# A graph kernel on one core: the key batch of the edge windows made in three pieces at steps 28, 30 and 32 of a chunk instead of in one at step 43

## Chip, cores and metric

One Trainium2 chip, one of its cores. The metric is the time of one execution in microseconds (us) on the device. Engines are named as the profile names them: PE (TensorE matmul), PEld (its weight load), DVE (VectorE), ACT (ScalarE), POOL (GpSimd), SP (SyncE, here the issuer of most transfers).

## What is computed

Two pre-normed graph layers over 6250 nodes with 256 features and 200000 edges, sorted by destination:

```python
h = jnp.maximum(_layernorm(x, axis=-1), 0.0)
# first layer: attention over the edges into each node
h = h @ Wv + bv;  q = h @ wq + bq;  k = h @ wk + bk
e = q[src] + k[dst]
c = jnp.where(e > 0, e, 0.2 * e)
ex = jnp.exp(c - segment_max(c, dst)[dst])
x = x + segment_sum(h[src] * (ex / segment_sum(ex, dst)[dst])[:, None], dst)
# second layer: degree-scaled messages, two 256x256 products, leaky relu, row norm
```

## The kernel before

Nodes are cut into 49 blocks of 128. The first layer doesn't gather rows: for each block of destinations it counts how many edges come from each source node, as a matrix `Cr` of 49 x 128 counts per destination, and multiplies dense weights by it. Destinations are worked in **chunks** of three blocks (`CB = 3`; 16 chunks of three and one of one, numbered here from 0), and each chunk is a loop of 49 **steps**, one for each block `u` of sources. Each engine has its own program, written out by hand in a fixed order, and semaphores tie them. At step `u` of chunk `c`:

- DVE makes `exponents(c, u + 4)` (L1373, tile `tl`, a ring of `NT = 8` tiles), then `weights(c, u)` (L1379: the exponentials times the counts). These two take the loop from step to step; the rest is added at set steps.
- ACT makes `exps(c, u + 4)` (L1572), then what is due, then `degrees(c, u)` (L1581 and its accumulator read).
- PE makes `sums(c, u)` (L1752): for each of the three blocks one product of `tl` by `hv`, in two matmul records. It waits for `w_made`, that is for `weights(c, u)`.

Woven into chunk `c` is the making of the counts for chunk `c + 1`: at the steps of `OH_AT` (0, 3, 6, 9, 13, 16, 19, 22, 26, 29, 32, 36) DVE makes a pair of one-hot tiles `ohl`, `ohk` (L1358, L1361) from the keys `keyv`; one and two steps later PE multiplies them (`build`, L1744) and ACT copies the two banks to `Cr` (`copy_bank`, L1565). At step 39 the last of three `levels` (L1772) is run on PE, at 42 DVE reads it (`maxima`, L1386 to L1395), at 41 PE turns the result into rows (`rows_of`, L1781), which ACT copies to `K1` and `K2` (L1587, L1589) at 43, and with those DVE starts the exponents of chunk `c + 1` at its step 45.

The **keys** of the edges come in seven batches of four groups of 128 windows (the last batch has one group). A batch is used up by about 2.7 chunks. Batch 0 is made ahead of the loop; batches 1 to 6 are made in chunks 0, 3, 6, 8, 11 and 14:

```python
        def key_batches(c):
            return [k for k in range(1, NKB) if 8 * k // 3 - 2 == c]
```

The path of a batch: POOL fetches sources and destinations with indirect transfers (L1205) into `wsrc` and `wdst`, as soon as the batch before is made; DVE runs `window_keys` (L1285 to L1292: eight instructions, most of which wait for the one before by `own`) behind step 43; PE turns it with eight transposes (`turn_keys`, L1723) at step 45 into the bank `rx`, which `rows_of` uses also; ACT copies it to `keyv` (`copy_keys`, L1550) at step 47.

Of the kernel before, what the change touches and what calls it, by code (L numbers as in the profile page):

```python
# [35 lines left out]
PRESENT_AT = 42  # L36
AHEAD = 3
ROWS_AT = 41
KEYS_AT = 43
UPC = (13, 12, 12, 12)  # L40
NPC = len(UPC)
UAT = (0, 13, 25, 37)
# [22 lines left out]
def gnn(nc, x, src, dst, Wv, bv, wq, bq, wk, bk, W1, W2, b1, out):  # L65
# [18 lines left out]
    with ctx:  # L84
# [1133 lines left out]
        def _(dve):  # L1218
# [3 lines left out]
            def own(ins):  # L1222
                n_own[0] += 1
                ins.then_inc(S["v_own"], 1)
                dve.wait_ge(S["v_own"], n_own[0])
# [51 lines left out]
                    dve.wait_ge(S["proj"], u + 1)  # L1277
                    V.tensor_tensor(hv[:, u, :], acc[u % 4][:, 0:D + 2], bias_a[:], ALU.add).then_inc(S["hv_made"], 1)

            def window_keys(k):  # L1280
                js, n = batch_j(k), len(batch_j(k))
                dve.wait_ge(S["win_in"], 16 * 2 * (KJ * k + n))
                if k:
                    dve.wait_ge(S["wkT"], k)
                own(V.tensor_scalar(w_hi[:, 0:n, :], wsrc[:, 0:n, :], 7, None, ALU.logical_shift_right))  # L1285
                own(V.scalar_tensor_tensor(out=w_lk[:, 0:n, 0, :], in0=w_hi[:, 0:n, :], scalar=-float(W),
                                           in1=wsrc[:, 0:n, :], op0=ALU.mult, op1=ALU.add))
                for i, j in enumerate(js):
                    last = V.tensor_scalar(wdst[:, i, :].bitcast(f32), wdst[:, i, :], n2g[:, j:j + 1], float(NK), ALU.add, ALU.mult)
                own(last)  # L1290
                own(V.tensor_tensor(wdst[:, 0:n, :].bitcast(f32), wdst[:, 0:n, :].bitcast(f32), w_hi[:, 0:n, :], ALU.add))
                V.tensor_scalar(w_lk[:, 0:n, 1, :], wdst[:, 0:n, :].bitcast(f32), -1.0, float(KW), ALU.max, ALU.min) \  # L1292
                    .then_inc(S["wkey_made"], 1)

            stats(0)
            norms(0)
# [27 lines left out]
            own(V.tensor_copy(io_lo[:], slot[:].unsqueeze(2).to_broadcast([W, W, 2])))  # L1324
            own(V.tensor_copy(io_key[:], io_ki[:]))
            rows_out(32, 36)
            window_keys(0)
            rows_out(36, NK)
            dve.wait_ge(S["hv_made"], NK)
            own(V.tensor_copy(qk[:], hv[:, :, D:D + 2]))  # L1330
# [112 lines left out]
            with dve.If(RD > 0):  # L1443
                own(V.tensor_scalar(lim[:, 1:2], lim[:, 1:2], -1.0, None, ALU.mult))
                V.tensor_scalar(lev[:], slot[:, 0:LV], lim[:, 3:4], lim[:, 1:2], ALU.mult, ALU.add)
                V.tensor_scalar(q8[:], qk[:, :, 0], 0.8, None, ALU.mult)
                V.tensor_scalar(q2[:], qk[:, :, 0], 0.2, None, ALU.mult)
                own(V.tensor_scalar(kq[:], qk[:, :, 1], lim[:, 1:2], None, ALU.add))
                own(V.tensor_tensor(steps[:], lev[:].unsqueeze(1).to_broadcast([W, NK, LV]),
                                    qk[:, :, 0:1].to_broadcast([W, NK, LV]), ALU.is_le))  # L1450
                for i in range(CB * BB):
                    one_hots(i // BB, i % BB)
                maxima(0)
                dve.wait_ge(Z["kr_made"], 2)
                for u in range(LA):
                    exponents(0, u)
                for c in range(NCH):
                    more = c + 1 < NCH
                    for u in range(NK):
                        if u + LA == NK and more:  # L1460
                            dve.wait_ge(Z["kr_made"], 2 * (c + 2))
                        if u + LA < NK:
                            exponents(c, u + LA)
                        elif more:
                            exponents(c + 1, u + LA - NK)
                        weights(c, u)
                        if u == FINISH_AT and c:
                            finish(c - 1)
                        if c and u in (FINISH_AT + 2, FINISH_AT + 4, FINISH_AT + 6):
                            measure(CB * (c - 1) + (u - FINISH_AT) // 2 - 1)  # L1470
                        if more:
                            for i in range(BB * len(chunk(c + 1))):
                                if OH_AT[i] == u:
                                    one_hots(CB * (c + 1) + i // BB, i % BB)
                            if u == PRESENT_AT:
                                maxima(c + 1)
                        if u == KEYS_AT:
                            for k in key_batches(c):
                                window_keys(k)
                finish(NCH - 1)  # L1480
                for b in chunk(NCH - 1):
                    measure(b)
                dve.wait_ge(Z["bn_made"], NK)
                for b in range(NK):
                    last = V.bn_aggr(v_mv[:, b, :], v_stats[:, b, :])
                own(last)
                own(V.tensor_scalar(v_filled[:], v_den[:], 1e-30, None, ALU.is_gt))
                dve.wait_ge(Z["deg_made_d"], NK * NCH)
                own(V.tensor_reduce(v_deg[:], deg_p[:], AX.X, ALU.add))
                V.tensor_scalar(v_deg[:], v_deg[:], 1.0, None, ALU.max).then_inc(Z["sod_in"], 1)  # L1490
                V.tensor_scalar(v_var[:].unsqueeze(2), v_mv[:, :, 1:2], 1e-5, None, ALU.add).then_inc(Z["sod_in"], 1)
                dve.wait_ge(Z["sod_out"], 2)
                own(V.reciprocal(v_rso[:], v_sod[:]))
                own(V.reciprocal(v_rstd1[:], v_rstd[:]))
                own(V.scalar_tensor_tensor(out=v_nmr1[:].unsqueeze(2), in0=v_mv[:, :, 0:1], scalar=-1.0,
                                           in1=v_rstd1[:].unsqueeze(2), op0=ALU.mult, op1=ALU.mult))
                own(V.tensor_tensor(v_rstd[:], v_rstd1[:], v_rso[:], ALU.mult))
                V.tensor_tensor(v_nmr[:], v_nmr1[:], v_rso[:], ALU.mult).then_inc(Z["rs_made_d"], 1)
                for n in range(NK // FB):
                    us = slice(n * FB, n * FB + FB)  # L1500
                    dve.wait_ge(Z["a_made"], FB + (FB + 1) * n + 1)
                    V.tensor_tensor(halves[:, us, D:2 * D], f_in[n % 2][:], halves[:, us, 0:D].bitcast(f32),
                                    ALU.subtract).then_inc(Z["c_made"], 1)
                combine(0)
                for b in range(1, NK):
                    combine(b)
                    embed(b - 1)
                embed(NK - 1)
# [4 lines left out]
        def _(act):  # L1513
# [77 lines left out]
            with act.If(RD > 0):  # L1591
# [5 lines left out]
                for c in range(NCH):  # L1597
                    more = c + 1 < NCH
                    for u in range(NK):
                        if u + LA < NK:  # L1600
                            exps(c, u + LA)
                        elif more:
                            exps(c + 1, u + LA - NK)
                        if u == ROWS_AT + 2 and more:
                            key_rows(c + 1)
                        if u == KEYS_AT + 4:
                            for k in key_batches(c):
                                copy_keys(k)
                        if more:
                            for i in range(BB * len(chunk(c + 1))):  # L1610
                                for half in range(2):
                                    if OH_AT[i] + 1 + half == u:
                                        m = CB * (c + 1) * BANKS + BANK_G * i + 2 * half
                                        copy_bank(m)
                                        copy_bank(m + 1)
                        degrees(c, u)
# [62 lines left out]
        def _(pe):  # L1679
# [35 lines left out]
            def turn_keys(k, c=0):  # L1715
                pe.wait_ge(S["wkey_made"], k + 1)
                if k == 0:
                    pe.wait_ge(S["hv_made"], NK)
                else:
                    pe.wait_ge(Z["kr_made"], 2 * (c + 2))  # L1720
                for n in range(len(batch_j(k))):
                    for a in range(2):
                        last = TE.transpose(rx[:].bitcast(bf16)[:, (2 * n + a) * W:(2 * n + a + 1) * W], w_lk[:, n, a, :],  # L1723
                                            ident_b[:])
                last.then_inc(S["wkT"], 1)
# [48 lines left out]

            def rows_of(c):
                if c:
                    pe.wait_ge(S["keys_made"], max([1] + [k + 1 for e in range(c - 1) for k in key_batches(e)]))
                for a, bank in ((0, rx), (1, mx)):
                    pe.wait_ge(Z["mk_made"], 2 * c + a + 1)
                    for i in range(len(chunk(c))):  # L1780
# [22 lines left out]
            with pe.If(RD > 0):  # L1803
# [6 lines left out]
                for c in range(NCH):  # L1810
                    more = c + 1 < NCH
                    for u in range(NK):
                        sums(c, u)
                        if more:
# [6 lines left out]
                                    levels(b)  # L1821
                            if u == ROWS_AT:
                                rows_of(c + 1)
                        if u == KEYS_AT + 2:
                            for k in key_batches(c):
                                turn_keys(k, c)
                pe.wait_ge(Z["c_made"], 1)
# [42 lines left out]
```

## Time and profile before

| | |
|---|---|
| median of 3 runs | 2218.94 us (2217.52 to 2218.98) |
| the profiled execution: its time | 2219.68 us |
| its span | 2217.9 us |
| PE busy | 2069.3 us, 93% |
| DVE busy | 1555.8 us, 70% |
| ACT busy | 1612.5 us, 73% |
| chain that ended last | PE 76%, DVE 19%, DMA 2%, ACT 2% |

The profiled execution took 1.8 us more than its span, and 0.74 us more than the median. The first layer's loop runs from 152 to some 1496 us of the span, the second layer from 1549 us to the end. A timeline row gives the start in us from the span's start, the length, the engine, the line and the tiles; in brackets stands how long the engine was idle ahead of it and what ended that.

### The profile page before, as it was taken

What the parts mean: (1) busy time and instruction counts of PE and PEld (TensorE: products, weight loads), DVE (VectorE), ACT (ScalarE), POOL (GpSimd) and SP (SyncE); (2) the same over time, 40 slices, a digit from 0 to 9 for tenths busy, and PEclk for the clock granted to TensorE, in tenths of its full rate; (3) what the DMA queues carried; (4) which work ended last, traced back from release to release, by engine and by line L of the source; (5) the groups of instructions that cost most, each with busy time, mean ns of one, the idle gap of its engine ahead of it and who ended that gap; (6) DMA issues with size and microseconds to landing.
All of it is one profiled execution on the core that took longest, in us unless ns stands there. A gap on an engine that the chain in (4) does not pass through costs nothing.

```text
span 2217.9 us, 37020 instructions
## 1 busy us (share of the span) xinstructions
PE 2069.3 (93%) x14122; PEld 1732.2 (78%) x14122; DVE 1555.8 (70%) x3175; ACT 1612.5 (73%) x3879; POOL 106.3 (5%) x90
## 2 busy tenths in 40 slices
PE   4769999999999999999999999990999999999998
PEld 4658888888888888888888888860888888888886
DVE  7679999999999999999999999883222222222222
ACT  2559888888889889889889889887555555555553
POOL 5120200020000200200000000000000000000000
PEclk9869999999999999999999999995999999999999
DMA  6021211121111112112112112105244443334441
GB/s 176 12 105 59 83 71 62 73 81 62 74 71 76 69 72 83 61 74 88 44 76 88 52 66 88 44 12 210 97 143 146 150 136 135 135 137 144 148 146 47
DMA packets 64514, 204.96 MB, mean 92 GB/s; under 512 B 11341, under 2 KB 50587, under 8 KB 51787
## 3 DMA queue, kind: packets, MB, share of 16 engines
q1 hardware_dynamic: 59851, 195.88, 24.0%
q0 software_dynamic: 2800, 5.33, 0.9%
q10 hardware_dynamic: 1680, 1.31, 0.4%
q8 instruction: 114, 1.87, 0.4%
q14 instruction: 69, 0.57, 0.1%
HBM read 110.99 MB, written 91.51 MB: 91 GB/s over the span
## 4 chain that ended last, share of the span: by engine, by line
PE 76%; DVE 19%; DMA 2%; ACT 2%; issue 1%; DVEq 0%; SPq 0%
PE ps_a L1835 25%; PE ps_q L1752 10%; PE ps_k L1752 9%; PE ps_m L1752 9%; PE ps_a L1752 9%; DVE tl L1373 4%; DVE tl L1379 4%; PE ps_o L1799 4%; DVE ohl L1358 3%; PE ps_t L1744 3%; PE ps_h L1772 3%; PE ps_o L1744 2%; DVE ohk L1361 2%; PE ps_t L1791 1%; DMA f_in<-x1d 1%
## 5 line engine op out<-in xcount | busy, mean ns | idle before, releaser
L1835 PE MATMUL ps_a<-halves,tur 128*128 128x512 f32 x2401 | 579.5, 397 | 56.4 <-ACT tur L1635 56.4
L1835 PEld LDWEIGHTS ps_a<-halves,tur 128*128 128x128 f32 x2401 | 448.8, 189 | 150.0 <-issue 56.8
L1572 ACT ACTIVATE tl<-tl,q 128x384 f32<-128x384 f32 (+1 forms) x833 | 503.3, 605 | 34.6 <-DVE tl L1373 34.4
L1373 DVE SCALAR_TENSOR_TENSOR tl<-K,q,K 128x384 f32<-128x384 f32 (+1 forms) x833 | 494.9, 595 | 44.4 <-ACT K L1589 14.3
L1379 DVE SCALAR_TENSOR_TENSOR tl<-tl,Cr 128x384 f32<-128x384 f32 (+1 forms) x833 | 444.3, 533 | 1.7 <-ACT tl L1572 1.2
L1581 ACT ACTIVATE djunk<-Cr 128x384 bf16<-128x384 bf16 (+1 forms) x833 | 428.5, 514 | 0.1
L1752 PE MATMUL ps_q<-hv,tl 128*128 128x257 f32 x1274 | 388.2, 391 | 11.9 <-DVE tl L1379 10.8
L1752 PE MATMUL ps_m<-hv,tl 128*128 128x257 f32 x1176 | 360.7, 389 | 5.8 <-DVE tl L1379 4.8
L1752 PE MATMUL ps_a<-hv,tl 128*128 128x257 f32 x1176 | 359.8, 388 | 6.3 <-DVE tl L1379 5.4
L1752 PE MATMUL ps_k<-hv,tl 128*128 128x257 f32 x1176 | 359.6, 388 | 5.8 <-DVE tl L1379 5.1
L1417 DVE TENSOR_TENSOR usum<-ps_a,ulo 128x256 f32<-128x256 f32 x49 | 20.8, 425 | 476.7 <-ACT ulo L1646 476.7
L1565 ACT ACTIVATE Cr<-ps_t 128x392 bf16<-128x392 f32 x392 | 194.9, 497 | 170.4 <-PE ps_t L1744 162.6
L1635 ACT ACTIVATE tur<-ctb 128x1664 fp32r<-128x1664 bf16 x196 | 284.4, 1500 | 5.4 <-PE ps_a L1835 3.3
L1752 PEld LDWEIGHTS ps_q<-hv,tl 128*128 128x128 f32 x1274 | 227.5, 190 | 56.7 <-DVE tl L1379 29.2
L1752 PEld LDWEIGHTS ps_k<-hv,tl 128*128 128x128 f32 x1176 | 214.2, 190 | 39.5 <-DVE tl L1379 11.6
L1752 PEld LDWEIGHTS ps_a<-hv,tl 128*128 128x128 f32 x1176 | 212.2, 190 | 39.2 <-DVE tl L1379 11.8
L1752 PEld LDWEIGHTS ps_m<-hv,tl 128*128 128x128 f32 x1176 | 212.6, 190 | 38.6 <-DVE tl L1379 11.2
L1358 DVE TENSOR_TENSOR ohl<-io_lo,keyv 128x2048 bf16<-128x2048 bf16 x196 | 238.2, 1215 | 1.5 <-PE ps_o L1744 0.5
L1565 ACT ACTIVATE Cr<-ps_o 128x392 bf16<-128x392 f32 x392 | 195.8, 499 | 0.0
L1361 DVE TENSOR_TENSOR ohk<-io_key,keyv 128x1568 bf16<-128x1568 bf16 x196 | 189.3, 966 | 0.0
L1581 ACT ACTIVATION_READ_ACCUMULATOR djunk<-Cr 128x1 f32 x833 | 171.0, 205 | 0.0
L1744 PEld LDWEIGHTS ps_t<-ohk,ohl 128*128 128x128 bf16 x1568 | 113.8, 100 | 72.8 <-DVE ohk L1361 13.3
(172 smaller groups left out, 1600.4 us busy)
## 6 DMA issues: line engine op xcount, KB each, us to landing
countd<-Cr SPq DMA_DIRECT2D x49, 1568.0 KB, 5.8
ctb<-countd SPq DMA_DIRECT2D x49, 1568.0 KB, 6.8
x1d<-dx SPq DMA_DIRECT2D x49, 128.0 KB, 1.8
f_in<-x1d SPq DMA_DIRECT2D x7, 896.0 KB, 5.2
ux<-x1d SPq DMA_DIRECT2D x49, 128.0 KB, 2.2
dx<-in_x SPq DMA_DIRECT2D x48, 128.0 KB, 2.0
out<-uy SPq DMA_DIRECT2D x48, 128.0 KB, 1.7
xa<-in_x SPq DMA_DIRECT2D x2, 1536.0 KB, 17.5
```

The lines of the kernel that those rows point to most:

```text
L1358: V.tensor_tensor(ohl[n % 2][:], io_lo[:].unsqueeze(1).to_broadcast([W, BG // 2, W, 2]), keyv[:, 0, g0:g0 + BG].rearrange("p (g a) -> p g ...
L1361: V.tensor_tensor(ohk[n % 2][:], io_key[:].unsqueeze(1).to_broadcast([W, BG // 2, KW, 2]), keyv[:, 1, g0:g0 + BG].rearrange("p (g a) -> p ...
L1373: V.scalar_tensor_tensor(out=tl[:, t % NT, 0:n * W], in0=K1[c % 2][:, 0:n * W], scalar=q8[:, u:u + 1], in1=K2[c % 2][:, 0:n * W], op0=ALU. ...
L1379: V.scalar_tensor_tensor(out=tile3(c, u), in0=tile3(c, u), scalar=1e30, in1=Cr[:, s0:s0 + n, u, :], op0=ALU.min, op1=ALU.mult).then_inc(Z[ ...
L1565: A.activation(Cr[:, b % (2 * CB), :, d0:d0 + GD * BANK_G].rearrange("p h (g a) -> p h g a", a=GD), cb[m % 2][:, 0:BANK_G * KW].rearrange( ...
L1572: A.activation(tl[:, t % NT, 0:n], tl[:, t % NT, 0:n], ACT.Exp, bias=q2[:, u:u + 1]) \
L1581: A.activation(djunk[:, 0:n, :], Cr[:, s0:s0 + n, u, :], ACT.Copy, accum_out=deg_p[:, u, c:c + 1]) \
L1635: A.activation(tur[j][:], ctb[b % 3][:, UAT[j]:UAT[j] + UPC[j], :], ACT.Copy).then_inc(Z["turned"], 1)
L1744: last = TE.matmul(cb[m % 2][:, g * KW:(g + 1) * KW], ohl[n % 2][:, gi // 2, :, gi % 2], ohk[n % 2][:, gi // 2, :, gi % 2], start=True, st ...
L1752: return TE.matmul(acc[b % 4][:, 0:D + 1], tl[:, tile_no(c, v) % NT, i * W:(i + 1) * W], hv[:, v, 0:D + 1], start=(v == 0), stop=(v == NK ...
L1799: last = TE.matmul(ps_o[:, 0:D], uT[b % 2][:, c, :], (W1_s, W2_s)[c // 2][:, c % 2, :], start=(c == 0), stop=(c == 3))
L1835: last = TE.matmul(ps_a[b % 2][:, 0:2 * D], tur[j][:, v, :], halves[:, u, :], start=(u == 0), stop=(u == NK - 1))
```

## The change

The batch of keys is made by `window_keys(k, third)` in three pieces, at steps 28, 30 and 32 of the same chunk. PE turns it at step 34 (before 45), ACT copies it at step 36 (before 47), ahead of the chunk's last two builds. No instruction is added or taken away. PE's waits are moved to match: `turn_keys` needs only the rows of this chunk copied, and `rows_of` the keys of this chunk copied, as both use the bank `rx`.

```diff
-KEYS_AT = 43
+KEYS_AT = (28, 30, 32)
...
+            def window_keys(k, third):
...
+                if third == 0:
...
+                    own(V.tensor_scalar(w_hi[:, 0:n, :], wsrc[:, 0:n, :], 7, None, ALU.logical_shift_right))
+                    own(V.scalar_tensor_tensor(out=w_lk[:, 0:n, 0, :], in0=w_hi[:, 0:n, :], scalar=-float(W),
...
+                elif third == 1:
+                    for i, j in enumerate(js):
...
+                else:
+                    own(V.tensor_tensor(wdst[:, 0:n, :].bitcast(f32), wdst[:, 0:n, :].bitcast(f32), w_hi[:, 0:n, :], ALU.add))
+                    V.tensor_scalar(w_lk[:, 0:n, 1, :], wdst[:, 0:n, :].bitcast(f32), -1.0, float(KW), ALU.max, ALU.min) \
...
-                        if u == KEYS_AT:
-                            for k in key_batches(c):
-                                window_keys(k)
+                        for k in key_batches(c):
+                            if u in KEYS_AT:
+                                window_keys(k, KEYS_AT.index(u))
...
+                        if u == KEYS_AT[-1] + 4:
+                            for k in key_batches(c):
+                                copy_keys(k)
                         if u == ROWS_AT + 2 and more:
                             key_rows(c + 1)
-                        if u == KEYS_AT + 4:
-                            for k in key_batches(c):
-                                copy_keys(k)
...
-                    pe.wait_ge(Z["kr_made"], 2 * (c + 2))
+                    pe.wait_ge(Z["kr_made"], 2 * (c + 1))
...
-                    pe.wait_ge(S["keys_made"], max([1] + [k + 1 for e in range(c - 1) for k in key_batches(e)]))
+                    pe.wait_ge(S["keys_made"], max([1] + [k + 1 for e in range(c) for k in key_batches(e)]))
...
-                        if u == KEYS_AT + 2:
+                        if u == KEYS_AT[-1] + 2:
                             for k in key_batches(c):
                                 turn_keys(k, c)
```

How it moves the rows of DVE in chunk 3 (batch 2), from the weights of step 30 to those of step 33. Before:

```order
L1379 SCALAR_TENSOR_TENSOR tl<-tl,Cr 128x384
L1373 SCALAR_TENSOR_TENSOR tl<-K_94,q_60,K_96 128x384
L1379 SCALAR_TENSOR_TENSOR tl<-tl,Cr 128x384
L1373 SCALAR_TENSOR_TENSOR tl<-K_94,q_60,K_96 128x384
L1379 SCALAR_TENSOR_TENSOR tl<-tl,Cr 128x384
L1358 TENSOR_TENSOR ohl_83<-io_lo,keyv 128x2048
L1361 TENSOR_TENSOR ohk_85<-io_key,keyv 128x1568
L1373 SCALAR_TENSOR_TENSOR tl<-K_94,q_60,K_96 128x384
L1379 SCALAR_TENSOR_TENSOR tl<-tl,Cr 128x384
```

With the change (L1378 and L1384 are the exponents and weights, L1363 and L1366 the one-hots):

```order
L1384 SCALAR_TENSOR_TENSOR tl<-tl,Cr 128x384
L1291 TENSOR_SCALAR wdst<-wdst,n2g 128x128 x4
L1378 SCALAR_TENSOR_TENSOR tl<-K_94,q_60,K_96 128x384
L1384 SCALAR_TENSOR_TENSOR tl<-tl,Cr 128x384
L1378 SCALAR_TENSOR_TENSOR tl<-K_94,q_60,K_96 128x384
L1384 SCALAR_TENSOR_TENSOR tl<-tl,Cr 128x384
L1363 TENSOR_TENSOR ohl_83<-io_lo,keyv 128x2048
L1366 TENSOR_TENSOR ohk_85<-io_key,keyv 128x1568
L1295 TENSOR_TENSOR wdst<-wdst,w_hi 128x512
L1296 TENSOR_SCALAR w_lk<-wdst 128x4x128
L1378 SCALAR_TENSOR_TENSOR tl<-K_94,q_60,K_96 128x384
L1384 SCALAR_TENSOR_TENSOR tl<-tl,Cr 128x384
```

The second piece stands behind the weights of step 30, the third between the one-hots of step 32 and the exponents and weights of step 33; the first (L1286, L1287) stands in the same way behind the weights of step 28.

PE in the same chunk, from the sums of step 34 on. Before:

```order
L1752 MATMUL ps_k<-hv,tl 128x257
L1752 MATMUL ps_m<-hv,tl 128x257
L1752 MATMUL ps_a<-hv,tl 128x257
L1744 MATMUL ps_t<-ohk_85,ohl_83 128x98 x4
L1744 MATMUL ps_o<-ohk_85,ohl_83 128x98 x4
L1752 MATMUL ps_k<-hv,tl 128x257
```

With the change:

```order
L1757 MATMUL ps_k<-hv,tl 128x257
L1757 MATMUL ps_m<-hv,tl 128x257
L1757 MATMUL ps_a<-hv,tl 128x257
L1749 MATMUL ps_t<-ohk_85,ohl_83 128x98 x4
L1749 MATMUL ps_o<-ohk_85,ohl_83 128x98 x4
L1728 MATMUL ps_a<-ident_b,w_lk 128x128 x8
L1757 MATMUL ps_k<-hv,tl 128x257
```

The eight transposes follow the build of step 34 directly; before they stood alone behind the sums of step 45.

## Rows read from the trace of the kernel before

**Rows 1.** The profile's page: busy time, share of the span and instructions of each engine
```profile
PE 2069.3 (93%) x14122; PEld 1732.2 (78%) x14122; DVE 1555.8 (70%) x3175; ACT 1612.5 (73%) x3879; POOL 106.3 (5%) x90
```

**Rows 2.** Timeline, DVE: the maxima of chunks 2 and 4
```profile
390.13 0.26 DVE L1386 TENSOR_SCALAR nb_t<-ps_h 128x96 f32<-128x96 f32 x1 [1.87 <-PE ps_h L1772]
...
555.58 0.26 DVE L1386 TENSOR_SCALAR nb_t<-ps_h 128x96 f32<-128x96 f32 x1 [1.87 <-PE ps_h L1772]
```

**Rows 3.** Timeline, DVE: chunk 3, its maxima, its key batch, the exponents behind it
```profile
472.32 0.26 DVE L1386 TENSOR_SCALAR nb_t<-ps_h 128x96 f32<-128x96 f32 x1 [1.87 <-PE ps_h L1772]
...
474.50 0.42 DVE L1285 TENSOR_SCALAR w_hi<-wsrc 128x512 int32<-128x512 int32 x1
...
475.68 0.88 DVE L1289 TENSOR_SCALAR wdst<-wdst,n2g 128x128 f32<-128x128 int32 x4
476.59 0.69 DVE L1291 TENSOR_TENSOR wdst<-wdst,w_hi 128x512 f32<-128x512 f32 x1
...
477.66 0.61 DVE L1373 SCALAR_TENSOR_TENSOR tl<-K,q,K 128x384 f32<-128x384 f32 x1
```

**Rows 4.** Timeline, PE: the transposes at step 45 of chunk 3 and the sums behind
```profile
481.50 0.61 PE L1723 MATMUL ps_a<-ident_b,w_lk 128*128 128x128 bf16 x8
481.94 0.65 PE L1752 MATMUL ps_k<-hv,tl 128*128 128x257 f32 x2
```

**Rows 5.** Windows, chunk 3: busy PE, PEld, DVE, ACT, POOL; clock, DMA share, GB/s
```profile
449.00:461.00 12.00, 12.00 (x89) 10.40 (x86) 12.00 (x21) 10.18 (x29) 0.00 (x0) 1.00 0.26 104
```

**Rows 6.** Timeline, DVE: the weights of step 33 of chunk 3
```profile
457.76 0.55 DVE L1379 SCALAR_TENSOR_TENSOR tl<-tl,Cr 128x384 f32<-128x384 f32 x1
```

**Rows 7.** Timeline, PE: the first sums of steps 33 and 34 of chunk 3
```profile
460.04 0.60 PE L1752 MATMUL ps_k<-hv,tl 128*128 128x257 f32 x2
...
461.72 0.66 PE L1752 MATMUL ps_k<-hv,tl 128*128 128x257 f32 x2
```

**Rows 8.** Timeline, DVE: the weights of step 7 of chunk 4
```profile
498.58 0.55 DVE L1379 SCALAR_TENSOR_TENSOR tl<-tl,Cr 128x384 f32<-128x384 f32 x1
```

**Rows 9.** Timeline, PE: the first sums of steps 7 and 8 of chunk 4
```profile
499.18 0.70 PE L1752 MATMUL ps_q<-hv,tl 128*128 128x257 f32 x2 [0.62 <-DVE tl L1379]
...
500.97 0.66 PE L1752 MATMUL ps_q<-hv,tl 128*128 128x257 f32 x2
```

**Rows 10.** Timeline, DVE: chunk 0, exponents of step 32, weights of step 33
```profile
206.07 0.62 DVE L1373 SCALAR_TENSOR_TENSOR tl<-K,q,K 128x384 f32<-128x384 f32 x1 [0.32 <-PE ps_m L1752]
...
209.62 0.55 DVE L1379 SCALAR_TENSOR_TENSOR tl<-tl,Cr 128x384 f32<-128x384 f32 x1
```

**Rows 11.** Timeline, PE: the first sums of step 33 of chunk 0
```profile
212.38 0.60 PE L1752 MATMUL ps_q<-hv,tl 128*128 128x257 f32 x2
```

**Rows 12.** Timeline, DVE: chunk 14, weights of step 33; its small batch, start and follower
```profile
1366.17 0.55 DVE L1379 SCALAR_TENSOR_TENSOR tl<-tl,Cr 128x384 f32<-128x384 f32 x1
...
1382.91 0.22 DVE L1285 TENSOR_SCALAR w_hi<-wsrc 128x128 int32<-128x128 int32 x1
...
1384.29 0.61 DVE L1373 SCALAR_TENSOR_TENSOR tl<-K,q,K 128x384 f32<-128x384 f32 x1
```

**Rows 13.** Timeline, PE: the sums of step 33 of chunk 14
```profile
1368.45 0.60 PE L1752 MATMUL ps_m<-hv,tl 128*128 128x257 f32 x2
```

**Rows 14.** Timeline, DVE: the weights of step 37 of chunk 3
```profile
463.80 0.55 DVE L1379 SCALAR_TENSOR_TENSOR tl<-tl,Cr 128x384 f32<-128x384 f32 x1
```

**Rows 15.** Timeline, PE: the first sums of step 37 of chunk 3
```profile
466.12 0.60 PE L1752 MATMUL ps_k<-hv,tl 128*128 128x257 f32 x2
```

**Rows 16.** Timeline, ACT: the first bank copy of step 37; the key copy of step 47
```profile
467.81 0.50 ACT L1565 ACTIVATE Cr<-ps_t 128x392 bf16<-128x392 f32 x1 [0.40 <-PE ps_t L1744]
...
482.15 1.02 ACT L1550 ACTIVATE keyv<-ps_a 128x1024 bf16<-128x1024 bf16 x1 [0.19 <-issue]
```

**Rows 17.** Windows: the first sums of chunk 0, and a stretch soon behind them
```profile
152.00:161.00 9.00, 6.95 (x18) 4.62 (x19) 8.36 (x14) 2.04 (x5) 0.00 (x0) 0.50 0.01 3
162.00:171.00 9.00, 9.00 (x67) 7.75 (x66) 8.44 (x14) 8.92 (x26) 0.00 (x0) 1.00 0.00 0
```

More of the change, by code:

```diff
@@ L1278, in rows_out @@
                     V.tensor_tensor(hv[:, u, :], acc[u % 4][:, 0:D + 2], bias_a[:], ALU.add).then_inc(S["hv_made"], 1)
-            def window_keys(k):
+            def window_keys(k, third):
                 js, n = batch_j(k), len(batch_j(k))
[L1282 to L1293, printed above, removed]
+                if third == 0:
+                    dve.wait_ge(S["win_in"], 16 * 2 * (KJ * k + n))
+                    if k:
+                        dve.wait_ge(S["wkT"], k)
+                    own(V.tensor_scalar(w_hi[:, 0:n, :], wsrc[:, 0:n, :], 7, None, ALU.logical_shift_right))
+                    own(V.scalar_tensor_tensor(out=w_lk[:, 0:n, 0, :], in0=w_hi[:, 0:n, :], scalar=-float(W),
+                                               in1=wsrc[:, 0:n, :], op0=ALU.mult, op1=ALU.add))
+                elif third == 1:
+                    for i, j in enumerate(js):
+                        last = V.tensor_scalar(wdst[:, i, :].bitcast(f32), wdst[:, i, :], n2g[:, j:j + 1], float(NK),
+                                               ALU.add, ALU.mult)
+                    own(last)
+                else:
+                    own(V.tensor_tensor(wdst[:, 0:n, :].bitcast(f32), wdst[:, 0:n, :].bitcast(f32), w_hi[:, 0:n, :], ALU.add))
+                    V.tensor_scalar(w_lk[:, 0:n, 1, :], wdst[:, 0:n, :].bitcast(f32), -1.0, float(KW), ALU.max, ALU.min) \
+                        .then_inc(S["wkey_made"], 1)
             stats(0)
@@ L1326, in _ @@
             rows_out(32, 36)
-            window_keys(0)
+            for third in range(3):
+                window_keys(0, third)
             rows_out(36, NK)
```

## The prediction

> **What bounds the kernel now.** I read the page first: PE is busy for 93% of the span, DVE for 70%, ACT for 73% [rows 1]. Those are averages over two layers, and the change lies in the first, so next I read the timeline of one engine by steps. The reader should look at how far DVE is ahead of PE, from the end of the weights of a step to PE's first sums of it. At step 33 of chunk 3 the weights end at 457.76 + 0.55 = 458.31 [rows 6] and PE takes them at 460.04 [rows 7]: 1.73 us ahead. And DVE has no idle time there, it is busy for 12.00 of the 12.00 us between 449 and 461, steps 28 to 36 of its program [rows 5]. So in this part of a chunk, where one-hots are made, PE sets the pace with DVE full beside it, and DVE's lead is all that separates the two. Where the lead is gone PE waits: at step 7 of chunk 4 the weights end at 498.58 + 0.55 = 499.13 and PE starts at 499.18, having been idle for 0.62 us [rows 8, 9]. I take from this that PE starts 0.05 us after the weights it waits for. Last, at step 42 DVE waits 1.87 us for PE's levels in every chunk [rows 2, 3]. There DVE is tied to PE again: whatever PE has lost by then, DVE, and with it the next chunk, has lost too.
>
> **What a batch costs now.** The maxima of neighbouring chunks stand 472.32 - 390.13 = 82.19 us apart where no batch lies between them, and 555.58 - 472.32 = 83.26 where batch 2 does [rows 2, 3]: 1.07 us for one batch. Of it PE's transposes take 481.94 - 481.50 = 0.44 us [rows 4], which stay, as PE has them at step 34 instead. What can be won is the other 1.07 - 0.44 = 0.63 us, which is PE waiting behind a late DVE at step 44 and at the start of the next chunk. With steps 43 to 48 free of the batch I take all of it as won. Its bounds are 0 and 0.63 us a batch.
>
> **What DVE is charged at steps 28 to 32.** From rows 3, start to start: the first piece 475.68 - 474.50 = 1.18 us, the second 476.59 - 475.68 = 0.91, the third 477.66 - 476.59 = 1.07. Together 3.16 us, waits on its own instructions included, and none is added by the cut. The first two have each two steps behind them. But nothing in those steps gives time back: DVE is full, so its delay adds up instead of draining: 1.18, 2.09, then 3.16 us ahead of the weights of step 33.
>
> **Where PE meets it.** In chunk 3 the weights of step 33 end at 458.31 + 3.16 = 461.47, PE starts at 461.52 where it started at 460.04: a wait of 1.48 us. A step that starts behind a wait also runs longer: 500.97 - 499.18 = 1.79 us [rows 9] against 461.72 - 460.04 = 1.68 for the like step without a wait [rows 7], so 0.11 more. That is 1.59 us lost. The net for a full batch is 1.59 - 0.63 = **+0.96 us**. Batches 2 to 5 (chunks 3, 6, 8, 11) lie alike: 3.84 us.
>
> Chunk 0 (batch 1) has more room. DVE is ahead 212.38 - (209.62 + 0.55) = 2.21 us at step 33, and ahead of the exponents of step 32 it is idle for 0.32 us, waiting for PE to free a tile [rows 10, 11], which takes up that much of the delay. The wait there is 3.16 - 0.32 - 2.21 + 0.05 = 0.68 us, with the restart 0.79, net +0.16. Chunk 14 (batch 6) has one group of windows: 1384.29 - 1382.91 = 1.38 us of DVE against a lead of 1368.45 - (1366.17 + 0.55) = 1.73 [rows 12, 13]. No wait, and nothing won: 0. **Sum: 3.84 + 0.16 = +4.0 us.**
>
> **What hides the rest.** At step 37 the lead was 466.12 - (463.80 + 0.55) = 1.77 us [rows 14, 15]. DVE comes 3.16 us later, PE 1.59 and 0.44 (the transposes) later, so 0.64 is left: no second wait. ACT's copy of the keys (1.02 us) goes ahead of the bank copies of step 37, where ACT has 0.40 us idle [rows 16]; PE arrives there 1.59 + 0.44 = 2.03 us later and ACT's own work is shifted by about 1.5 + 1.0 = 2.5, of which 0.40 is idle time: about even. If ACT is a few tenths late, PE's next need of those banks is a step (about 1.7 us) later. POOL starts the fetch of the next batch some ten steps earlier; it isn't needed for more than two chunks, and DVE's rows beside the same fetches at chunk 4's start have the usual lengths [rows 8]. SP has nothing that moves. The wait of `rows_of` for this chunk's keys stands at step 41, five steps behind the copy: no cost.
>
> **Against which time.** The profiled execution took 2219.68 us, with +4.0 it would be 2223.7. It lay 0.74 us over the median of 2218.94, so I forecast a median of **2222.9 us**, 0.18% more. A measurement of this kernel tells about 0.2% (4.4 us) from no change; the forecast is just inside it.
>
> **The rivals.**
>
> *The pieces are hidden (5%).* If only the piece placed just ahead of a step counted, the third, 1.07 us, would fit in the lead of 1.73 [rows 3, 6, 7], PE would never wait and five batches would win 0.63 us each: 2218.94 - 3.15 = 2215.8. For it speaks that each piece is shorter than the lead; against it that DVE is never idle there [rows 5]. It decides at a DVE delay of 1.73 us at step 33.
>
> *ACT takes the place of the wait removed (8%).* The key copy at step 36 makes the bank copies of step 37 late, PE's build at step 38 finds its banks unread and waits, and by 41 this is in the maxima. The price is at most the copy less the idle time, 1.02 - 0.40 = 0.62 us a batch [rows 16], 3.1 for five: 2226.0, slower than can be measured as no change. It decides where ACT's delay passes PE's by more than 0.40 us plus the step between. For it speaks that ACT is busy too, 10.18 of 12.00 us in the stretch [rows 5]; against it the step of room.
>
> *The clock falls (4%).* TensorE ran at 0.50 of its clock (1.2 GHz) in the first sums of chunk 0, behind PE's idle times there, and at full clock (2.4 GHz) soon after: 18 matmuls in 9 us, then 67 [rows 17]. No wait of PE in the loop's later chunks has been as long as the new 1.5 us. If such a wait dropped the clock for a stretch of 9 us, it would cost some 4.5 us, five times 22: about 2245. The waits of 0.62 us [rows 9] left it alone. The page "TensorE: Matmul & The Clock Gate" of the Trainium skill (Part 1, on the gate) says that the throttled clock is the default and that activity is what releases it, which is a rule against putting idle time into a full PE. By that rule a long enough wait would bring this rival's 2245; the loop's rows agree with it as far as they go, as the busy stretch has the full clock, and none shows a single wait of this size inside it.
>
> *The gain isn't won (6%).* The waits at chunk starts have another cause and stay: then 1.59 x 4 + 0.79 - 0.05 = 7.1 us lost, 2226.0. Against it: the pair of distances in rows 2 and 3 differs by nothing but the batch.
>
> **How the numbers follow.** The forecast has 77%. Its own spread is 2221.5 to 2224.3: some 0.2 us for each batch's wait, and 0.7 us for the medians of a few runs. A quarter of it (0.20) lies over the 4.4 us bound. Slower: 0.20 + 0.08 + 0.04 + 0.06 = 0.38. Faster by over 0.2% would ask for 4.4 us, more than the 3.15 that can be won in all: 0.02 for what I don't see. The remaining 0.60 is no difference. The range takes in the forecast and the two rivals at 2226.0; its low end allows each of five waits 0.45 us less than worked out (2.2 us in all) and 0.7 for the medians: 2220.0 to 2226.0.
>
> **What would show it.** In the profile of the changed kernel: in chunks 3, 6, 8 and 11 an idle time of PE of about 1.5 us ahead of the first sums of step 33, ended by DVE's weights, and about 0.7 in chunk 0; none in chunk 14. The maxima of the chunk with a full batch come 82.19 + 1.59 + 0.44 = 84.2 us after those before, the next ones 82.2 after that. ACT's idle time at step 37 near zero, no new wait of PE for ACT at step 38. The clock at full through the loop. The forecast is wrong if PE doesn't wait at step 33, if it waits again at 34 to 38, or if chunks behind a batch still take longer than 82.2.

## The result

The changed kernel took 2221.53 us (median of 18 runs, 2218.64 to 2224.08), the one before 2217.09 us in as many: a ratio of 1.0020, with a 95% interval from 1.0013 to 1.0028. That is 4.4 us more, between 2.9 and 6.2. The profiled execution of the changed kernel has a span of 2218.8 us, only 0.9 more than that of before. That it shows so little is due mainly to the part ahead of the loop: the first maxima of all (ahead of chunk 0) came at 141.43 us here and at 145.59 before. In the experiments below, which share the code up to there, they came anywhere from 139.5 to 145.2. So the loop is compared from maxima to maxima. From the first to the last of them it took 1453.08 - 145.59 = 1307.49 us before and 1452.82 - 141.43 = 1311.39 us with the change: **+3.90 us**.

One more part varies by itself, the start of chunk 0. Up to step 27 of chunk 0 all the kernels here run the same code, yet from the first maxima to PE's first sums of that step they took between 56.1 and 57.4 us. The granted clock of TensorE differed there too: over 14 us that begin 6 us behind the first maxima, the mean granted clock was 0.64 before and with the change, and 0.76 in the kernel of "Beside the maxima" below, which took 56.30 us. The two kernels compared here happen to agree in this stretch (202.82 - 145.59 = 57.23 and 198.69 - 141.43 = 57.26 us). From step 27 of chunk 0 to the last maxima it is 1453.08 - 202.82 = 1250.26 and 1452.82 - 198.69 = 1254.13 us: +3.87. Totals of the experiments are given by this second distance where it matters.

The profile's page of the changed kernel, with engine busy times that are nearly those of before (ACT's is 2.0 us less, POOL's 4.2), and the clock of TensorE granted in 40 slices, in tenths:

```profile
PE 2068.6 (93%) x14122; PEld 1732.2 (78%) x14122; DVE 1555.9 (70%) x3175; ACT 1610.5 (73%) x3879; POOL 102.1 (5%) x90
...
PEclk9869999999999999999999999995999999999999
```

DVE's timeline of the changed kernel, the maxima of chunks 2, 3 and 4, which answer to [rows 2, 3], and then the last of all:

```profile
386.04 0.26 DVE L1391 TENSOR_SCALAR nb_t<-ps_h 128x96 f32<-128x96 f32 x1 [1.87 <-PE ps_h L1777]
...
470.23 0.26 DVE L1391 TENSOR_SCALAR nb_t<-ps_h 128x96 f32<-128x96 f32 x1 [1.86 <-PE ps_h L1777]
...
552.43 0.26 DVE L1391 TENSOR_SCALAR nb_t<-ps_h 128x96 f32<-128x96 f32 x1 [1.87 <-PE ps_h L1777]
...
1452.82 0.18 DVE L1391 TENSOR_SCALAR nb_t<-ps_h 128x32 f32<-128x32 f32 x1
```

The distance into chunk 3 is 84.19 us instead of 82.19, the next 82.20 instead of 83.26. DVE at the same place, the third piece and what it holds up:

```profile
454.34 0.97 DVE L1366 TENSOR_TENSOR ohk<-io_key,keyv 128x1568 bf16<-128x1568 bf16 x1
455.23 0.68 DVE L1295 TENSOR_TENSOR wdst<-wdst,w_hi 128x512 f32<-128x512 f32 x1
455.95 0.43 DVE L1296 TENSOR_SCALAR w_lk<-wdst 128x512 bf16<-128x512 f32 x1
456.29 0.61 DVE L1378 SCALAR_TENSOR_TENSOR tl<-K,q,K 128x384 f32<-128x384 f32 x1
456.82 0.55 DVE L1384 SCALAR_TENSOR_TENSOR tl<-tl,Cr 128x384 f32<-128x384 f32 x1
```

And PE, from the last sums of step 32 to the transposes:

```profile
455.52 0.60 PE L1757 MATMUL ps_a<-hv,tl 128*128 128x257 f32 x2
457.42 0.70 PE L1757 MATMUL ps_k<-hv,tl 128*128 128x257 f32 x2 [1.30 <-DVE tl L1384]
...
459.20 0.66 PE L1757 MATMUL ps_k<-hv,tl 128*128 128x257 f32 x2
...
460.94 0.61 PE L1728 MATMUL ps_a<-ident_b,w_lk 128*128 128x128 bf16 x8
461.38 0.65 PE L1757 MATMUL ps_k<-hv,tl 128*128 128x257 f32 x2
```

The weights of step 33 end at 456.82 + 0.55 = 457.37 and PE starts 0.05 us later. Without a wait the next sums start 0.43 us behind the last, at 455.95, so PE has lost 1.47 us (shown as 1.30 idle, since the modelled end of a matmul lies later). The same stands in chunks 6, 8 and 11, with 1.29 to 1.31 us. In chunk 0 it is smaller, and chunk 14 has none. PE's row at step 33 of chunk 0:

```profile
208.84 0.70 PE L1757 MATMUL ps_q<-hv,tl 128*128 128x257 f32 x2 [0.42 <-DVE tl L1384]
```

ACT, with the key copy at step 36 and the first bank copy of step 37 right behind, its 0.40 us of idle time [rows 16] gone:

```profile
463.77 1.03 ACT L1555 ACTIVATE keyv<-ps_a 128x1024 bf16<-128x1024 bf16 x1
...
465.72 0.50 ACT L1570 ACTIVATE Cr<-ps_t 128x392 bf16<-128x392 f32 x1
```

### The profile page after: what moved, and what is told of

Same layout as the page of the kernel before. It is cut to its first block, busy times and chain, and to the rows that moved or that the text cites. A ratio compares the mean times of both kernels' runs of the same rounds, so it can differ in the third digit from the quotient of the medians.

```text
span 2218.8 us, 37032 instructions
## 1 busy us (share of the span) xinstructions
PE 2068.6 (93%) x14122; PEld 1732.2 (78%) x14122; DVE 1555.9 (70%) x3175; ACT 1610.5 (73%) x3879; POOL 102.1 (5%) x90
## 3 DMA queue, kind: packets, MB, share of 16 engines
q10 hardware_dynamic: 1680, 1.31, 0.4%
q8 instruction: 114, 1.87, 0.3%
## 4 chain that ended last, share of the span: by engine, by line
PE 74%; DVE 20%; ACT 2%; DMA 2%; issue 2%; DVEq 0%; SPq 0%
PE ps_a L1840 25%; PE ps_q L1757 10%; PE ps_k L1757 8%; PE ps_a L1757 8%; PE ps_m L1757 8%; DVE tl L1384 4%; DVE tl L1378 4%; PE ps_o L1804 4%; DVE ohl L1363 4%; PE ps_t L1749 3%; PE ps_h L1777 3%; DVE ohk L1366 2%; PE ps_o L1749 2%; PE ps_t L1796 1%; DMA f_in<-x1d 1%
## 5 line engine op out<-in xcount | busy, mean ns | idle before, releaser
L1378 DVE SCALAR_TENSOR_TENSOR tl<-K,q,K 128x384 f32<-128x384 f32 (+1 forms) x833 | 496.3, 596 | 48.8 <-ACT K L1594 22.1
L1384 DVE SCALAR_TENSOR_TENSOR tl<-tl,Cr 128x384 f32<-128x384 f32 (+1 forms) x833 | 445.6, 535 | 1.8 <-ACT tl L1577 1.2
L1363 DVE TENSOR_TENSOR ohl<-io_lo,keyv 128x2048 bf16<-128x2048 bf16 x196 | 238.6, 1217 | 1.5 <-PE ps_o L1749 0.5
L1366 DVE TENSOR_TENSOR ohk<-io_key,keyv 128x1568 bf16<-128x1568 bf16 x196 | 189.7, 968 | 0.0
```

The source lines that it names most:

```text
L1363: V.tensor_tensor(ohl[n % 2][:], io_lo[:].unsqueeze(1).to_broadcast([W, BG // 2, W, 2]), keyv[:, 0, g0:g0 + BG].rearrange("p (g a) -> p g ...
L1366: V.tensor_tensor(ohk[n % 2][:], io_key[:].unsqueeze(1).to_broadcast([W, BG // 2, KW, 2]), keyv[:, 1, g0:g0 + BG].rearrange("p (g a) -> p ...
L1378: V.scalar_tensor_tensor(out=tl[:, t % NT, 0:n * W], in0=K1[c % 2][:, 0:n * W], scalar=q8[:, u:u + 1], in1=K2[c % 2][:, 0:n * W], op0=ALU. ...
L1384: V.scalar_tensor_tensor(out=tile3(c, u), in0=tile3(c, u), scalar=1e30, in1=Cr[:, s0:s0 + n, u, :], op0=ALU.min, op1=ALU.mult).then_inc(Z[ ...
```

## The experiments

The theory to test: **a batch costs what DVE's delay exceeds its lead over PE by, taken where that excess is largest before the next point at which DVE waits for PE anyway.** Rivals: the place of the transposes and the key copy; that each piece is set against the lead at its own place, so that the cut hides work; something particular to steps 28 to 32. Each kernel differs from the changed one in its numbers `KEYS_AT` (DVE's pieces), `TURN_AT` (PE's transposes), `COPY_AT` (ACT's copy) and, where the transposes lie behind step 43, in the two waits of before. "Pair" is the distance of maxima into chunk 3 plus that into chunk 4: 165.45 us before, 166.39 with the change, 164.38 for two chunks without a batch. Times are given for the three kernels that ran 11 times; the others ran once each and are read by their distances alone.

### Only DVE's pieces early

```diff
 KEYS_AT = (28, 30, 32)
+TURN_AT = 45
+COPY_AT = 47
```

> DVE's three pieces stay at steps 28, 30 and 32, but PE turns the batch at step 45 and ACT copies it at step 47, as before the change. My theory (DVE's added delay of 3.16 us against a lead of 1.73 us at step 33 is the whole loss): the idle time of PE of 1.3 us ahead of the sums of step 33 of chunks 3, 6, 8 and 11 stays as in the changed kernel. Counted from maxima to maxima, the pair of distances around a full batch adds up to the same 166.4 us as with the change (82.19 + 1.58, then 82.19 + 0.44 to 0.50), only the transposes' 0.44 us stand in the second distance. Rival (the place of the transposes and of ACT's key copy, ahead of the last builds, is what costs): the pair falls towards 165.5 us, that of the kernel before.

PE's timeline, step 33 of chunk 3, and DVE's maxima of chunks 2 to 4:

```profile
453.33 0.60 PE L1760 MATMUL ps_a<-hv,tl 128*128 128x257 f32 x2
455.24 0.70 PE L1760 MATMUL ps_k<-hv,tl 128*128 128x257 f32 x2 [1.31 <-DVE tl L1386]
```

```profile
383.85 0.26 DVE L1393 TENSOR_SCALAR nb_t<-ps_h 128x96 f32<-128x96 f32 x1 [1.87 <-PE ps_h L1780]
...
467.62 0.26 DVE L1393 TENSOR_SCALAR nb_t<-ps_h 128x96 f32<-128x96 f32 x1 [1.43 <-PE ps_h L1780]
...
549.81 0.26 DVE L1393 TENSOR_SCALAR nb_t<-ps_h 128x96 f32<-128x96 f32 x1 [1.87 <-PE ps_h L1780]
```

The wait is there in full (1.31 us), without the moved transposes and copy: it is DVE's. But the pair is 83.77 + 82.19 = 165.96 us, neither the 166.4 that I expected nor the rival's 165.5. Moving the transposes, and ACT's copy with them, accounts for 0.43 us of the change's loss, and it is PE's step 34 that holds it: 461.38 - 459.20 = 2.18 us with the change, 458.76 - 457.02 = 1.74 here. At step 45 the transposes' 0.44 us don't show in the second distance at all. I had booked them as a cost that stays. The last two experiments say why they were free. One chunk behind a batch did take longer here, chunk 7 with 82.69 us; "Where the transposes are free" comes to it.

### One piece at step 28

```diff
-KEYS_AT = (28, 30, 32)
+KEYS_AT = (28, 28, 28)
+TURN_AT = 34
+COPY_AT = 36
```

> The batch is made in one piece behind step 28; transposes at 34 and copy at 36 as in the change. My theory (DVE has no idle time from step 13 to 40, so delays add up and the cut doesn't matter for the total): the 3.16 us are there in full before step 30, where the lead was 1.98 us. PE waits 1.98 - 3.16 = -1.18, so about 1.2 us, at step 30 already, and some 0.2 to 0.3 more at step 33; the distance of maxima over a full batch is 84.2 to 84.3 us, as with three pieces (84.20). Rival (each piece is set against the lead at its own place, so cutting hides work): one piece of 3.16 us costs clearly more than three, by 1 us a batch or more.

PE's timeline, steps 30 and 33 of chunk 3:

```profile
449.43 0.70 PE L1760 MATMUL ps_k<-hv,tl 128*128 128x257 f32 x2 [1.07 <-DVE tl L1386]
...
454.44 0.70 PE L1760 MATMUL ps_k<-hv,tl 128*128 128x257 f32 x2
```

The wait moved to step 30, with a trace of it left at 33 (0.70 us for the first sums), and the distance is 467.26 - 383.06 = 84.20 us, the changed kernel's to 0.01. The cut into pieces hides nothing where DVE has no idle time between the pieces.

### The third piece late

```diff
-KEYS_AT = (28, 30, 32)
+KEYS_AT = (28, 30, 43)
+TURN_AT = 45
+COPY_AT = 47
```

> Two pieces at 28 and 30, the third at step 43, transposes at 45 and copy at 47. My theory gives a dose: DVE is 2.09 us late at step 33 against a lead of 1.73, so PE comes 2.09 - 1.73 + 0.05 = 0.41 us later there (some 0.24 us shown as idle), and the restart costs 0.1; the third piece of 1.07 us fits in the lead behind the maxima. The pair of distances is 164.4 + 0.5 + 0.45 = 165.35 us. Rival (a wait at step 33 that doesn't follow the size of DVE's delay, for instance one for the transposed keys or for a semaphore): idle at step 33 stays near 1.3 us or goes to nothing.

```profile
453.44 0.70 PE L1760 MATMUL ps_k<-hv,tl 128*128 128x257 f32 x2 [0.25 <-DVE tl L1386]
```

PE's row at step 33: 0.25 us where 0.24 was expected. The wait follows the size of the delay, 3.16 or 2.09 us, less the 1.73 us of lead. The pair is 82.70 + 82.19 = 164.89 us, again 0.45 under the sum, which has the transposes in it.

### Three steps decide: 34, 35, 36 against 37, 38, 39

```diff
-KEYS_AT = (28, 30, 32)
+KEYS_AT = (34, 35, 36)
+TURN_AT = 44
+COPY_AT = 46
```

> Pieces at 34, 35 and 36, transposes at 44, copy at 46. My theory (the loss is the largest excess of DVE's delay over its lead, the lead being least behind one-hots): the 3.16 us meet the lead of 1.77 us at step 37, PE waits 1.44 us there (1.3 shown as idle), with the restart 1.5; none at step 33. The distance over a full batch is 83.7 us, the next 82.2. Rival (the loss has to do with the particular steps 28 to 32, where builds stand): no such wait.

> The same three pieces three steps later, at 37, 38 and 39, behind the last one-hots. My theory: leads are 2.45, 3.19 and 4.72 us at steps 38, 39 and 40 against delays of 1.18, 2.09 and 3.16, so PE waits nowhere and a batch costs nothing: distances 82.2 to 82.3 and 82.1 to 82.2. Rival (only idle time of DVE hides the pieces, as at 40 to 42): DVE isn't idle before step 41, so a wait would show at 38 to 40.

The second kernel differs from the first in `KEYS_AT = (37, 38, 39)` alone. PE's row at step 37 of chunk 3, pieces at 34, 35 and 36:

```profile
465.42 0.70 PE L1760 MATMUL ps_k<-hv,tl 128*128 128x257 f32 x2 [1.25 <-DVE tl L1386]
```

With (37, 38, 39) PE isn't idle from step 28 to 42 of the chunk. The distances into the chunk's maxima are 83.70 and 82.28 us, as expected. The next, 82.68 and 82.60, are not: both were expected at 82.2, and both kernels have the transposes at step 44.

### Beside the maxima

```diff
-KEYS_AT = (28, 30, 32)
+KEYS_AT = (39, 40, 41)
+TURN_AT = 45
+COPY_AT = 47
```

> The three pieces are moved to steps 39, 40 and 41, where DVE had 0.21, 0.65 and 1.87 us of idle time ahead of the maxima (2.7 us in all) and leads of 3.2 to 5.7 us; transposes at 45 and copy at 47 as before. My theory: no wait of PE at step 33, none at step 44 and no late DVE at the start of the next chunk; maxima come at most 0.5 us later on DVE without PE waiting for them, so a full batch costs the transposes' 0.44 to 0.5 us alone. The pair of distances adds up to 164.9 us against 165.45 before and 166.4 with the change; the loop is shorter by about 0.6 us for each of five batches, 3 us in all: some 0.14% under the kernel before, 0.34% under the changed one. Rival (what the next chunk loses behind a batch has another cause, such as ACT's key copy at step 47): the pair stays at 165.4 us, the time that of the kernel before.

**2209.16 us against 2215.11 us for the kernel before on the same chip, ratio 0.9972 (0.9963 to 0.9981)**: faster than the kernel before. The changed kernel, slower than that one, did not run beside it. DVE's timeline of chunk 3:

```profile
463.79 0.55 DVE L1386 SCALAR_TENSOR_TENSOR tl<-tl,Cr 128x384 f32<-128x384 f32 x1
464.25 0.25 DVE L1393 TENSOR_SCALAR nb_t<-ps_h 128x96 f32<-128x96 f32 x1
...
546.35 0.26 DVE L1393 TENSOR_SCALAR nb_t<-ps_h 128x96 f32<-128x96 f32 x1 [1.87 <-PE ps_h L1780]
```

The 1.87 us that DVE idled ahead of the maxima have gone into the pieces, and the maxima come 0.09 us late (82.28 us), which is given back by the next (82.10). The pair is 164.37 us, that of two chunks without a batch: the batch costs nothing. I had expected 164.9 and a gain of 3 us. The first to the last maxima took 1301.68 us, 5.8 less than before, but 0.93 of that is the start of chunk 0, which has nothing to do with the edit (56.30 against 57.23 us). From step 27 of chunk 0 on it is 1441.13 - 195.75 = 1245.38 us, 4.9 less: five times 1.07, less some 0.4 in chunk 7. The times say 4.2 to 8.2 us. The expectation was too small for the reason of the first experiment: the whole 1.07 us of a batch can be won, not 0.63.

> The batch uncut, in one piece behind step 41; transposes at 45, copy at 47. My theory by now: a batch costs what DVE's delay exceeds its lead by, and between step 40 and the maxima DVE has 2.5 us of idle time and leads of 4.8 us and more, so 3.16 us in one piece make the maxima 0.6 us late, which PE's row making (1.2 us behind them) doesn't feel. The distance into the maxima of a batch's chunk is about 82.8 us, the next about 81.6, their sum 164.4 as with pieces at 39, 40 and 41 (82.28 + 82.10); the time is theirs, 0.27% under the kernel before. Rival (the cut into pieces is what made the gain): PE waits, the sum is over 165 us.

In one piece (`KEYS_AT = (41, 41, 41)`) the maxima come 0.47 us late, 82.66 and then 81.72 us: the same 164.38. The time is 2214.49 against 2218.02 us, ratio 0.9982 (0.9973 to 0.9991). Its interval overlaps that of the three pieces, so the times don't tell the two apart, nor do the pairs or the distances from step 27 of chunk 0 on (1245.40 us here). It is the place that counts, not the cut.

### Where the transposes are free

```diff
-TURN_AT = 45
-COPY_AT = 47
+TURN_AT = 44
+COPY_AT = 46
```

> Pieces at 39, 40 and 41, transposes at 44 and copy at 46. With the copy at 47 one pair of distances stood out, chunk 7's 82.60 us: its first one-hots need batch 3 at once and DVE waited 0.41 us for ACT's key copy. My theory: a copy one step earlier takes that wait away, chunk 7's distance falls to 82.1 to 82.2, everything else stays, 0.4 to 0.5 us in all, which the times can hardly show (ratio to before 0.997). Rival (the 0.4 to 0.5 us are the transposes, not hidden there): the distance stays at 82.6.

Pieces at 39, 40 and 41 here. The expectation failed: chunk 7 stayed at 82.60 and all others behind a full batch rose to 82.60 too (551.11 - 468.51 into chunk 4); from step 27 of chunk 0 to the last maxima it took 1447.03 - 199.50 = 1247.53 us, 2.7 less than the kernel before, so nearly half of the gain of 4.9 is gone. The time is 2216.78 against 2218.02 us, ratio 0.9993 (0.9984 to 1.0002), from 3.5 us less to 0.4 more, which agrees but would not show it. In chunk 7 the wait of 0.41 us for the key copy is gone as expected; the 0.5 us that all these chunks have took its place. DVE's exponents of step 48 and of the next chunk's step 0 show where it comes from, first with the transposes at 45, then with them at 44:

```profile
472.10 0.62 DVE L1380 SCALAR_TENSOR_TENSOR tl<-K,q,K 128x384 f32<-128x384 f32 x1 [0.21 <-PE ps_a L1760]
...
473.40 0.62 DVE L1380 SCALAR_TENSOR_TENSOR tl<-K,q,K 128x384 f32<-128x384 f32 x1 [0.21 <-PE ps_a L1760]
```

```profile
476.36 0.62 DVE L1380 SCALAR_TENSOR_TENSOR tl<-K,q,K 128x384 f32<-128x384 f32 x1 [0.21 <-PE ps_a L1760]
...
478.17 0.62 DVE L1380 SCALAR_TENSOR_TENSOR tl<-K,q,K 128x384 f32<-128x384 f32 x1 [0.72 <-PE ps_a L1760]
```

DVE's exponents at step 0 take the tile that PE frees with the sums of step 45. Transposes ahead of those sums make DVE wait 0.72 us instead of 0.21, just where DVE goes into one-hots and the finish of the old chunk with PE soon waiting behind it. Behind the sums of 45 they fall on PE alone, into time in which it would have waited for DVE. PE's rows with the transposes at 45 show it, first among the first sums of chunk 3, with no batch in front, then those of chunk 4, behind a batch:

```profile
396.37 0.70 PE L1760 MATMUL ps_k<-hv,tl 128*128 128x257 f32 x2 [0.30 <-DVE tl L1386]
```

```profile
477.61 1.66 PE L1760 MATMUL ps_q<-hv,tl 128*128 128x257 f32 x6
```

The wait of 0.30 us for DVE, which with its restart is about the transposes' length, isn't there behind a batch. With the transposes at 44 it is there again.

```diff
 KEYS_AT = (39, 40, 41)
-COPY_AT = 47
+COPY_AT = 46
```

> Pieces at 39, 40 and 41, transposes back at 45, copy at 46. What the runs before left open: with the transposes at 44 every chunk behind a batch took 82.60 us, with them at 45 82.10, but for chunk 7. My theory now: DVE's exponents at step 0 of the next chunk wait until PE has done the sums of step 45 (ring of eight tiles), so transposes ahead of those sums push DVE, and with it the DVE-bound start of the chunk, back by their length; behind them they are free. The distances behind a batch are 82.10 again. Chunk 7 stays at 82.6, as ACT had waited 1.1 us for the transposes ahead of its copy there already and can't copy sooner. Rival (it was the copy's step, 46 against 47, that made the 0.5 us): 82.6 in all of them.

> Pieces at 39, 40 and 41, transposes a step later, at 46, copy at 47. My theory (transposes behind the sums of step 45 are free): distances behind a batch stay at 82.1, but in chunk 7, whose one-hots at step 0 need the batch, DVE waits 1.3 us longer for the key copy than the 0.41 us with the transposes at 45, 1.7 in all, and its distance grows by about 1.3, to 83.9 us. Rival (the transposes' cost grows or shrinks evenly with their step): another value than 82.1 in all chunks behind a batch.

The distance into chunk 4 is 552.12 - 470.02 = 82.10 and 553.27 - 471.17 = 82.10 us, and that into chunk 7 799.23 - 716.63 = 82.60 and 801.69 - 717.77 = 83.92. DVE's rows at the first one-hots of chunk 7, with the transposes at 45 and copy at 46, and with 46 and 47:

```profile
727.27 1.23 DVE L1365 TENSOR_TENSOR ohl<-io_lo,keyv 128x2048 bf16<-128x2048 bf16 x1 [0.41 <-ACT keyv L1558]
```

```profile
729.71 1.23 DVE L1365 TENSOR_TENSOR ohl<-io_lo,keyv 128x2048 bf16<-128x2048 bf16 x1 [1.71 <-ACT keyv L1558]
```

In these chunks both came as expected. The 0.5 us belong to the transposes' step, not the copy's; and batch 3, which the first one-hots of chunk 7 need at once, pays for the step that its transposes come later (0.41, then 1.71 us of waiting). What I hadn't expected is that batch 6 pays too: with the transposes at 46 DVE waits 0.74 us for its keys at the start of chunk 15, and the last distance is 1450.28 - 1377.09 = 73.19 us, where all others have 72.35 to 72.52.

## Why the prediction was right, and where it wasn't

- **The loss at step 33** was right in place, cause and size: 1.48 us expected in a full batch, 1.47 measured; restart 0.11 expected, 459.20 - 457.42 = 1.78 against 1.68, so 0.10. The three pieces cost DVE what they had cost in one: 1.18, 0.91 and 1.06 us, start to start. (The profile counts 12 instructions more, all of them semaphore waits that the cut adds to DVE's program; they took no time that shows.) In chunk 0 the step ahead of the wait took 208.84 - 206.89 = 1.95 us, against 1.36 before, so PE lost 0.59 us instead of 0.68. In chunk 14 there was no wait, as forecast. At step 37 the lead left was 464.04 - 463.38 = 0.66 us, where 0.64 was worked out.
- **The split of what a batch costs failed.** The step "of it PE's transposes take 0.44 us, which stay" was wrong: they were free at step 45 and are paid at step 34. So 1.07 us are won, not 0.63, and 0.44 lost anew. The two errors cancel, as 0.63 had been got by taking off the same 0.44: 1.57 + 0.44 - 1.07 = +0.94 a batch, against +0.96. That the total came out in spite of the wrong split is luck, and the three experiments built on the split each missed by 0.4 to 0.5 us. It shows alone in chunk 14, where nothing was lost or won by forecast: its two transposes, at step 34 now, made the distance 82.29 instead of 82.19 us.
- **The sum**: +4.0 us, measured +3.90 from maxima to maxima (+3.87 without the start of chunk 0) and +4.4 (2.9 to 6.2) in the times. The forecast of 2222.9 us rested on a median of three runs; against 2217.09, the median of 18, the same +4.0 would be 2221.1, and 2221.53 was measured.
- **The rivals**: the pieces were not hidden (one piece at 28 gives the same 84.20 us, and (37, 38, 39) shows where they would be). ACT's copy took no new wait: its idle time went to nothing and PE's next sums were on time. The next chunk gave back all of its part (82.20 us). The clock stayed at its upper level through the waits of 1.3 us; a window of the changed kernel behind the wait of chunk 3, and one over nearly the whole loop:

```profile
457.00:470.00 13.00, 12.58 (x130) 11.00 (x131) 11.37 (x21) 11.34 (x32) 11.14 (x7) 1.00 0.15 45
...
170.00:1480.00 1310.00, 1281.61 (x10074) 1085.98 (x10072) 1232.46 (x2260) 1115.71 (x3160) 51.98 (x34) 1.00 0.18 69
```

Behind the length stand PE's busy time and count, PEld, DVE, ACT and POOL; the granted clock is the 1.00 behind them. The Trainium skill ("TensorE: Matmul & The Clock Gate", Part 1) says that idle time brings the throttled clock back. In this trace single waits of 1.3 us did not: the granted clock is 1.00 over the whole window.

## What to carry to other kernels

Ask of moved work not whether each piece is shorter than the lead at its place, but what the delays sum to at the tightest lead before the moved engine next waits for the other. Here 3.16 us met a lead of 1.73 behind the last one-hots but one; some ten steps later, where that engine idled 2.7 us ahead of results it needs, the same work was free, cut or whole. And follow every instruction of the moved work by itself: eight transposes cost 0.44 us or nothing by where they stand: at step 34 PE is full and they cost their length, ahead of the one product whose tile the other engine waits for they hold up that engine, and right behind it they fill time in which PE would have waited.

## What the runs showed of the hardware that I had not expected

TensorE kept the upper clock level over single waits of 1.3 us, four in one loop. The part of the kernel ahead of the loop varied between executions of the same code by up to 5.7 us (139.5 to 145.2 us to the first maxima), and the start of chunk 0 by 1.3 us (56.1 to 57.4). Behind it, a chunk with no batch in it or in front of it took between 82.18 and 82.21 us in every kernel; changes of half a microsecond could be read there long before the times showed them.
